# Second layer of a two-layer graph network: gather order on GpSimd and loads moved ahead of the layers' border

## The chip, the core and the metric

The kernel runs on one core of a Trainium2 chip. The time is device microseconds of one execution. A core has five engines with their own instruction streams: PE (TensorE, matrix multiply), DVE (VectorE), ACT (ScalarE), POOL (GpSimd) and SP (SyncE). Here SP issues the plain loads and stores and POOL the gathers (indirect DMAs, which fetch rows by a list of indices). All transfers run on the core's 16 DMA engines. The engines are kept in step by semaphores only.

## The reference

Two layers of a graph network on 50,000 nodes of 128 features and 25,000 edges, whose list is sorted by `dst`:

```
h = max(layernorm(x), 0)
x = x + ((1 + eps) * h + segment_sum(h[src], dst)) @ W + b
h = max(layernorm(x), 0)
m = relu(concat(h[dst], h[src], edge_attr, u) @ W1.T + b1)      # one row an edge
a = segment_sum(m, dst)
x = x + relu(concat(h, a, u) @ W2.T + b2)
```

All is float32. Since the batch index is zero for every node, the parts with `u` are two constant columns.

## The kernel before

The nodes are padded to 50,176 rows and taken in 49 turns (`NB`) of 1024 rows. A search ahead of the layers finds where each half turn's edges begin; a turn has at most 640 edge places, five tiles of 128 (`TILES`), of which four are whole tiles of main edges and one holds the rest of both halves. `PW` (shown by the profile as pair_windows) keeps each turn's source and destination indices for both layers.

The first layer runs over the 49 turns. POOL gathers the rows of x at the edges' sources (XG, line 440), five gathers a turn. PE, DVE and ACT compute the new x, transposed (X1T), and its normalised form h1 (H1). SP stores both to scratch arrays in the chip's memory: x1t at line 382, h1 at line 389. The store of h1 of turn t is issued two passes of SP's loop after that of x1t of the same turn.

The second layer runs over the same 49 turns and needs for each turn t:

- `DB` and `EA`, the destinations of the edges at the end of each half and the edge attributes (`load_window`, SP, lines 397 and 400, in E_SLOTS = 3 buffers);
- `YD`, the turn's own 1024 rows of h1 (`load_h1`, SP, line 407, Y_SLOTS = 3);
- `XR`, the turn's x1t columns, to which the result is added (`load_x1t`, SP, line 413, 2 buffers); the sum is stored to the output at line 426;
- `YG`, the rows of h1 at the edges' sources: five gathers (`fetch_src`, POOL, line 457, E_SLOTS = 3). Any row of h1 may be asked for, so the first one waits until all 49 stores of h1 have landed;
- `YS`, the rows of h1 at the destinations of the four main tiles: four gathers (`fetch_dst`, POOL, line 449, D_SLOTS = 6). They lie in the turn itself, or just behind it, so those of the first six turns are issued when seven turns of h1 are stored, right behind the first layer's gathers.

On PE a pass of the second layer finishes turn i - 1 (lines 745 to 755), makes the messages of turn i (768 and 772) and begins turn i + 1: it transposes the rows of YD (722) and YS (728), takes the tail by a one-hot product (732), and transposes YG (788). `src_made` tells POOL that the YG buffer of a turn is free, `sel_made` that YS, YD and DB are. DVE builds the one-hots (564, 575) and adds XR (582); ACT copies from PSUM.

What sets the order around the change is written out by hand: POOL's list in `fast_pool` and SP's in `fast_sync`. Both engines go through their lists strictly in order, and a wait holds all that follows.

Of the kernel before, what the change touches and what calls it, by code (L numbers as in the profile page):

```python
# [17 lines left out]
NB = -(-N // SUPER)  # L18
# [27 lines left out]
AHEAD, PAIR_SLOTS, X_SLOTS = 6, 8, 4  # L46
# [12 lines left out]
def gnn_kernel(nc, x, pairs, dst, dst_last, eaT, consts, limits, iota, src_col, dst_col, dstf_col, out):  # L59
    h1_dram = nc.dram_tensor("h1_scratch", (ROWS, D), F32, kind="Internal").ap()  # L60
    x1t_dram = nc.dram_tensor("x1t_scratch", (D, ROWS), F32, kind="Internal").ap()
    x1_dram = nc.dram_tensor("x1_scratch", (ROWS, D), F32, kind="Internal").ap()
    agg_dram = nc.dram_tensor("agg_scratch", (ROWS, D), F32, kind="Internal").ap()
    x_chunk, h1_chunk = [t[:, :].rearrange("(t j p) d -> t p j d", j=CHUNKS, p=P) for t in (x, h1_dram)]
    dst_rows = dst.rearrange("(q e) -> q e", e=SEARCH_ROW)

    with ExitStack() as ctx:
# [7 lines left out]
        def sem(name):  # L75
            return sem_stack[-1].enter_context(nc.semaphore(name))
# [29 lines left out]
        def window_start(eng, half):  # L106
            return eng.value_load(starts[0:1, half:half + 1], min_val=0, max_val=E)

        def load_pairs(eng, t, h):
            at = window_start(eng, 2 * t + h)  # L110
            eng.dma_start(PW[:, t, 2 * h:2 * h + 2, :], pairs[bass.ds(at, MAIN), :].rearrange("(c p) w -> p c w", p=P))\
               .then_inc(pair_in[t % PAIR_SLOTS], 16)
            eng.dma_start(PW[REST * h:REST * (h + 1), t, 4, :], pairs[bass.ds(at + MAIN, REST), :])\
               .then_inc(pair_in[t % PAIR_SLOTS], 16)
# [160 lines left out]
        with ExitStack() as scope:  # L275
# [3 lines left out]
            G_SLOTS, S_SLOTS = 3, 3  # L279
# [5 lines left out]
            X1T = fsb("X1T", [P, S_SLOTS, SUPER])  # L285
            H1 = fsb("H1", [P, S_SLOTS, CHUNKS, D])
# [3 lines left out]
            RX = fsb("RX", [P, 2, STATS])  # L290
            NMR = fsb("NMR", [P, 2, STATS])

            Y_SLOTS, E_SLOTS, D_SLOTS = 3, 3, 6
            YD = fsb("YD", [P, Y_SLOTS, CHUNKS, D])
            YG = fsb("YG", [P, E_SLOTS, TILES, D])
            EA = fsb("EA", [P, E_SLOTS, 2, HALF_WINDOW])
# [27 lines left out]
            x1t_ready = sem("x1t_ready")  # L324
            x1_made = sem("x1_made")
            h1_ready = sem("h1_ready")
            x1t_stored = ring("x1t_stored", S_SLOTS)
            h1_stored = ring("h1_stored", S_SLOTS)
# [9 lines left out]
            src_made = sem("src_made")  # L338
            sel_half = sem("sel_half")
            sel_made = sem("sel_made")  # L340
# [21 lines left out]
            def columns(t):  # L362
                return slice(t * SUPER, (t + 1) * SUPER)

            def fast_sync(sp):
                def load_x(t):
                    if t >= X_SLOTS:
                        sp.wait_ge(z_made, t - X_SLOTS + 1)
                    sp.dma_start(XD[:, t % X_SLOTS, :, :], x_chunk[t]).then_inc(x_in[t % X_SLOTS], 16)

                for t in range(1, 3):
                    load_x(t)
                for t in range(2, AHEAD):
                    for h in range(2):
                        load_pairs(sp, t, h)
                for i in range(NB + 3):
                    if i + 3 < NB:
                        load_x(i + 3)
                    t = i - 1
                    if 0 <= t < NB:  # L380
                        sp.wait_ge(x1t_ready, t + 1)
                        sp.dma_start(x1t_dram[:, columns(t)], X1T[:, t % S_SLOTS, :]).then_inc(x1t_stored[t % S_SLOTS], 16)
                    if i + AHEAD < NB:
                        for h in range(2):
                            load_pairs(sp, i + AHEAD, h)
                    t = i - 3
                    if t >= 0:
                        sp.wait_ge(h1_ready, t + 1)
                        sp.dma_start(h1_chunk[t], H1[:, t % S_SLOTS, :, :]).then_inc(h1_stored[t % S_SLOTS], 16)

                def load_window(t):
                    if t >= E_SLOTS:
                        sp.wait_ge(sel_made, t - E_SLOTS + 1)
                        sp.wait_ge(msg_made, t - E_SLOTS + 1)
                    for h in range(2):
                        at = window_start(sp, 2 * t + h)
                        sp.dma_start(DB[:, t % E_SLOTS, h, :],
                                     dst[bass.ds(at + MAIN, REST)].rearrange("(a e) -> a e", a=1).partition_broadcast(P))\
                          .then_inc(db_in[t % E_SLOTS], 16)
                        sp.dma_start(EA[:, t % E_SLOTS, h, :], eaT[:, bass.ds(at, HALF_WINDOW)])\  # L400
                          .then_inc(ea_in[t % E_SLOTS], 16)

                def load_h1(t):
                    if t >= Y_SLOTS:
                        sp.wait_ge(sel_made, t - Y_SLOTS + 1)
                    sp.wait_ge(h1_stored[t % S_SLOTS], stored_of(t))
                    sp.dma_start(YD[:, t % Y_SLOTS, :, :], h1_chunk[t]).then_inc(yd_in[t % Y_SLOTS], 16)

                def load_x1t(t):
                    if t >= 2:  # L410
                        sp.wait_ge(out_ready, t - 1)
                    sp.wait_ge(x1t_stored[t % S_SLOTS], stored_of(t))
                    sp.dma_start(XR[:, t % 2, :], x1t_dram[:, columns(t)]).then_inc(xr_in[t % 2], 16)

                for t in range(2):
                    load_window(t)
                    load_h1(t)
                    load_x1t(t)
                for i in range(-1, NB + 1):
                    if 2 <= i + 3 < NB:  # L420
                        load_window(i + 3)
                        load_h1(i + 3)
                    t = i - 1
                    if 0 <= t < NB:
                        sp.wait_ge(out_ready, t + 1)
                        sp.dma_start(out[:, columns(t)], XR[:, t % 2, :]).then_inc(out_stored[t % 2], 16)
                    t = i
                    if 2 <= t < NB:
                        sp.wait_ge(out_stored[t % 2], 16 * (t // 2))
                        load_x1t(t)  # L430
                for s in range(2):
                    sp.wait_ge(out_stored[s], 16 * len(range(s, NB, 2)))

            def fast_pool(pool):
                for t in range(NB):
                    pool.wait_ge(pair_in[t % PAIR_SLOTS], 64 * (t // PAIR_SLOTS + 1))
                    if t >= G_SLOTS:
                        pool.wait_ge(he_made, t - G_SLOTS + 1)
                    for c in range(TILES):
                        nc.gpsimd.indirect_dma_start(  # L440
                            out=XG[:, t % G_SLOTS, c, :], out_offset=None, in_=x,
                            in_offset=bass.IndirectOffsetOnAxis(ap=PW[:, t, c, 0:1], axis=0))\
                            .then_inc(g_in[t % G_SLOTS], 16)
                    nc.gpsimd.tensor_scalar(rel[:, t, :], PW[:, t, :, 2].bitcast(F32), float(t * SUPER), None,
                                            ALU.subtract).then_inc(rel_ready, 1)

                def fetch_dst(t):
                    for c in range(4):
                        nc.gpsimd.indirect_dma_start(  # L449
                            out=YS[:, t % D_SLOTS, c, :], out_offset=None,  # L450
                            in_=h1_dram[0:min(t + 2, NB) * SUPER, :],
                            in_offset=bass.IndirectOffsetOnAxis(ap=PW[:, t, c, 1:2], axis=0))\
                            .then_inc(ys_in[t % D_SLOTS], 16)

                def fetch_src(t):
                    for c in range(TILES):
                        nc.gpsimd.indirect_dma_start(  # L457
                            out=YG[:, t % E_SLOTS, c, :], out_offset=None, in_=h1_dram,
                            in_offset=bass.IndirectOffsetOnAxis(ap=PW[:, t, c, 0:1], axis=0))\
                            .then_inc(yg_in[t % E_SLOTS], 16)  # L460

                for s in range(S_SLOTS):
                    pool.wait_ge(h1_stored[s], 16 * len(range(s, D_SLOTS + 1, S_SLOTS)))
                for t in range(D_SLOTS):
                    fetch_dst(t)
                for s in range(S_SLOTS):
                    pool.wait_ge(h1_stored[s], 16 * len(range(s, NB, S_SLOTS)))
                for t in range(NB):
                    if t >= E_SLOTS:
                        pool.wait_ge(src_made, t - E_SLOTS + 1)  # L470
                    fetch_src(t)
                    u = t + D_SLOTS - 1
                    if D_SLOTS <= u < NB:
                        pool.wait_ge(sel_made, u - D_SLOTS + 1)
                        fetch_dst(u)

            def fast_vector(dve):
                def pair_stats(t, k, rows):
# [655 lines left out]
```

## Time and profile before

| what | us |
|---|---|
| median of 3 runs | 1035.79 (1034.94 to 1038.21) |
| the profiled execution | 1033.14 |
| its span, first to last instruction | 1031.0 |
| busy of the span: PE, POOL, ACT, DVE | 938.3, 699.7, 635.5, 549.5 |
| mean granted clock of TensorE | 0.984 |

The first layer's last h1 store is issued at about 436 us and the second layer's first gather of source rows at 439.5 us of the span, so the border between the layers lies a little before the middle. An engine's busy share is not yet a bound: waits are read beside it, since an engine may be busy nearly all the time and still be let go by another. The time of a gather on POOL is that of its issue; its rows land later, and the profile shows the landing only by who waits for it.

### The profile page before, as it was taken

The page shows a single profiled execution, that of the slowest core. Times are in us where ns is not written, and L with a number is a line of the kernel's source. Part 1 is how long each engine was busy: PE and PEld are TensorE (multiplying, and loading weights), DVE is VectorE, ACT ScalarE, POOL GpSimd, SP SyncE. Part 2 cuts the span into 40 slices and gives each one's busy share as a digit, 9 for nine tenths or more (in the row PEclk, how much of TensorE's full clock was granted, in tenths as well). Part 3 has the DMA queues.
Part 4 walks back from the last instruction along what each step waited for, and adds up shares of the span by engine and source line. Part 5 has one row for each costly group of instructions (what it writes and reads, how often), then busy time and mean ns, then how long its engine had stood idle before and what let it go on. Part 6 is the DMA issues. An engine that isn't in the chain of part 4 may idle for free.

```text
span 1031.0 us, 16823 instructions
## 1 busy us (share of the span) xinstructions
PE 938.3 (91%) x4861; PEld 655.3 (64%) x4861; DVE 549.5 (53%) x1653; ACT 635.5 (62%) x1377; POOL 699.7 (68%) x743
## 2 busy tenths in 40 slices
PE   0599999999999999659999999999999999999997
PEld 0466666666666666436766766666666666666674
DVE  3799999999999999312222232232222322222322
ACT  0499999999999999714444444444444444444443
POOL 2777666666666667467777777777777777777710
PEclk9999999999999999959999999999999999999999
DMA  4569888888888887576877677777777776786762
GB/s 116 131 196 253 242 253 235 241 239 251 233 245 233 251 248 223 188 195 151 248 230 211 200 218 233 236 209 206 228 241 207 208 211 214 225 231 212 213 198 103
DMA packets 259740, 221.80 MB, mean 215 GB/s; under 512 B 66220, under 2 KB 229488, under 8 KB 259648
## 3 DMA queue, kind: packets, MB, share of 16 engines
q1 hardware_dynamic: 236464, 175.10, 57.9%
q0 software_dynamic: 22144, 45.40, 15.6%
q8 instruction: 40, 0.66, 0.3%
q14 instruction: 52, 0.43, 0.1%
q10 hardware_dynamic: 1040, 0.22, 0.1%
HBM read 143.56 MB, written 77.07 MB: 214 GB/s over the span
## 4 chain that ended last, share of the span: by engine, by line
PE 39%; POOL 35%; issue 12%; ACT 6%; DMA 4%; DVE 1%; POOLq 0%; ACTq 0%
POOL YG L457 20%; POOL YS L449 14%; PE ps L696 11%; PE ps L709 9%; ACT X1T L638 5%; PE pw L688 5%; PE ps L704 4%; DMA YG<-h_scratch,pair_windows 4%; PE ps L700 2%; PE ps L750 2%; PE pw L772 2%; PE ps L745 1%; POOL XG L440 1%; PE pw L788 1%; ACT H L613 1%
## 5 line engine op out<-in xcount | busy, mean ns | idle before, releaser
L440 POOL DMA_INDIRECT XG<-in_x_dram,pair_windows x245 | 244.3, 997 | 126.1 <-issue 73.4
L457 POOL DMA_INDIRECT YG<-h_scratch,pair_windows x245 | 247.4, 1010 | 87.5 <-issue 72.6
L449 POOL DMA_INDIRECT YS<-h_scratch,pair_windows x196 | 191.3, 976 | 62.2 <-issue 59.3
L582 DVE TENSOR_TENSOR XR<-ZR,XR 128x1024 f32<-128x1024 f32 x49 | 60.1, 1227 | 281.4 <-DMA XR<-x1t_scratch 248.7
L601 ACT ACTIVATE H<-XD,NMR,RX 128x128 f32<-128x128 f32 x392 | 163.9, 521 | 3.1 <-DVE NMR L508 3.1
L648 ACT ACTIVATE ZR<-ps,c_cols 128x1024 f32<-128x1024 f32 x49 | 54.5, 1113 | 166.6 <-PE ps L755 166.6
L613 ACT ACTIVATE H<-pw,NMR,RX 128x128 f32<-128x128 f32 x392 | 141.7, 473 | 1.1 <-DVE NMR L508 1.1
L696 PE MATMUL ps<-OH,HE 128*128 128x368 f32 (+1 forms) x392 | 126.0, 465 | 0.0
L750 PE MATMUL ps<-OH,M 128*128 128x368 f32 (+1 forms) x392 | 124.0, 459 | 0.0
L750 PEld LDWEIGHTS ps<-OH,M 128*128 128x128 f32 x392 | 74.5, 190 | 55.9 <-issue 23.4
L564 DVE TENSOR_SCALAR OHT<-DB,consts_sb 128x64 f32<-128x64 f32 x98 | 21.9, 272 | 155.7 <-DMA DB<-in_dst_dram 150.0
L709 PE MATMUL ps<-RT,w0s 128*128 128x512 f32 x196 | 97.1, 618 | 1.4 <-ACT RT L623 0.5
L745 PE MATMUL ps<-H1T,consts_sb 128*128 128x512 f32 x196 | 94.9, 606 | 0.0
L696 PEld LDWEIGHTS ps<-OH,HE 128*128 128x128 f32 x392 | 71.8, 193 | 33.3 <-issue 1.6
L528 DVE TENSOR_SCALAR OH<-iota_n,rel,RX 128x368 f32<-128x368 f32 (+2 forms) x245 | 92.4, 444 | 0.0
L654 ACT ACTIVATE MSGT<-pw,c_cols 128x512 f32<-128x512 f32 x49 | 33.7, 687 | 95.1 <-PE pw L772 95.1
L722 PE MATMUL ps<-consts_sb,YD 128*128 128x128 f32 x392 | 71.3, 277 | 16.2 <-DMA YD<-h_scratch 15.4
L575 DVE TENSOR_SCALAR OH<-iota_n,rel 128x368 f32<-128x368 f32 (+2 forms) x245 | 79.7, 390 | 0.0
L722 PEld LDWEIGHTS ps<-consts_sb,YD 128*128 128x128 f32 x392 | 51.6, 144 | 42.4 <-issue 41.3
L680 PEld LDWEIGHTS ps<-consts_sb,H 128*128 128x128 f32 x392 | 46.4, 143 | 43.9 <-issue 25.3
L479 DVE BATCH_NORM_STATS2 ST<-pw 128x6 f32<-128x256 f32 x196 | 69.7, 418 | 5.5 <-PE pw L688 5.5
L479 DVE BATCH_NORM_STATS2 ST<-XD 128x6 f32<-128x256 f32 x196 | 69.1, 414 | 4.7 <-issue 4.7
(94 smaller groups left out, 1571.8 us busy)
## 6 DMA issues: line engine op xcount, KB each, us to landing
XD<-in_x_dram SPq DMA_DIRECT2D x49, 512.0 KB, 4.3
x1t_scratch<-X1T SPq DMA_DIRECT2D x49, 512.0 KB
h_scratch<-H SPq DMA_DIRECT2D x49, 512.0 KB
YD<-h_scratch SPq DMA_DIRECT2D x49, 512.0 KB, 6.0
XR<-x1t_scratch SPq DMA_DIRECT2D x49, 512.0 KB
out_dram<-XR SPq DMA_DIRECT2D x49, 512.0 KB, 7.0
EA<-in_eaT_dram SPq DMA_DIRECT2D x98, 160.0 KB
XG<-in_x_dram,pair_windows POOLq DMA_INDIRECT x245
```

The source lines that it names most:

```text
L440: nc.gpsimd.indirect_dma_start(out=XG[:, t % G_SLOTS, c, :], out_offset=None, in_=x, in_offset=bass.IndirectOffsetOnAxis(ap=PW[:, t, c, 0: ...
L449: nc.gpsimd.indirect_dma_start(out=YS[:, t % D_SLOTS, c, :], out_offset=None, in_=h1_dram[0:min(t + 2, NB) * SUPER, :], in_offset=bass.Ind ...
L457: nc.gpsimd.indirect_dma_start(out=YG[:, t % E_SLOTS, c, :], out_offset=None, in_=h1_dram, in_offset=bass.IndirectOffsetOnAxis(ap=PW[:, t, ...
L479: return nc.vector.bn_stats(ST[:, t % 2, 2 * k:2 * k + 2, :].rearrange("p a b -> p (a b)"), rows)
L528: last = nc.vector.tensor_scalar(onehot_of(q, c), nodes_of(c), rel[:, t, c:c + 1], RX[:, q, s:s + 1], ALU.is_equal, ALU.mult)
L601: last = nc.scalar.activation(H[:, q, j, :], XD[:, t % X_SLOTS, j, :], ACT.Relu, bias=NMR[:, q, j:j + 1], scale=RX[:, q, j:j + 1])
L613: last = nc.scalar.activation(H1[:, t % S_SLOTS, j, :], ps[2 + t % 2][:, j * D:(j + 1) * D], ACT.Relu, bias=NMR[:, q, 14 + j:15 + j], scal ...
L696: nc.tensor.matmul(to[:, lo:hi], HE[:, q, c, :], OH[:, q, OH_AT[c]:OH_AT[c + 1]], start=False, stop=False, skip_group_check=True)
L709: last = nc.tensor.matmul(ps[1][:, at], w0s[:, :], RT[:, at], start=False, stop=True, skip_group_check=True)
L722: last = nc.tensor.matmul(turned[:, j * P:(j + 1) * P], h1, ident, is_transpose=True, start=True, stop=True, skip_group_check=True)
L745: nc.tensor.matmul(z[:, at], w2[0], H1T[:, t % 2, at], start=True, stop=False, skip_group_check=True)
L750: nc.tensor.matmul(z[:, lo:hi], M2[:, c * P:(c + 1) * P], OH[:, t % 2, OH_AT[c]:OH_AT[c + 1]], start=False, stop=False, skip_group_check=True)
```

## The change

Three things change, all in the order of issues; each transfer that was made is still made once.

- D_SLOTS goes from 6 to 8: YS has eight buffers, and the destination rows of eight turns are gathered right behind the first layer's gathers, when nine turns of h1 are stored. From then on the rows of turn t + 8 follow the source rows of turn t + 3.
- POOL gathers the source rows of turns 0, 1 and 2 one behind the other, before any further destination rows. In each later step it waits for `src_made` of turn t, gathers the source rows of turn t + 3, waits for `sel_made` of turn t and gathers the destination rows of turn t + 8.
- SP's functions are defined ahead of the first layer's loop. In its last passes the loop now also issues the edge windows of turns 0 and 1 (pass 46), h1 of turn 0 (pass 47) and of turn 1 (pass 48), and x1t of turn 0 with the edge window of turn 2 (pass 49). h1 of turn 2 and x1t of turn 1 follow behind the loop.

```diff
--- before.py
+++ after.py
@@ -290,7 +290,7 @@
             RX = fsb("RX", [P, 2, STATS])
             NMR = fsb("NMR", [P, 2, STATS])
 
-            Y_SLOTS, E_SLOTS, D_SLOTS = 3, 3, 6
+            Y_SLOTS, E_SLOTS, D_SLOTS = 3, 3, 8
             YD = fsb("YD", [P, Y_SLOTS, CHUNKS, D])
             YG = fsb("YG", [P, E_SLOTS, TILES, D])
             EA = fsb("EA", [P, E_SLOTS, 2, HALF_WINDOW])
@@ -368,6 +368,30 @@
                         sp.wait_ge(z_made, t - X_SLOTS + 1)
                     sp.dma_start(XD[:, t % X_SLOTS, :, :], x_chunk[t]).then_inc(x_in[t % X_SLOTS], 16)
 
+                def load_window(t):
+                    if t >= E_SLOTS:
+                        sp.wait_ge(sel_made, t - E_SLOTS + 1)
+                        sp.wait_ge(msg_made, t - E_SLOTS + 1)
+                    for h in range(2):
+                        at = window_start(sp, 2 * t + h)
+                        sp.dma_start(DB[:, t % E_SLOTS, h, :],
+                                     dst[bass.ds(at + MAIN, REST)].rearrange("(a e) -> a e", a=1).partition_broadcast(P))\
+                          .then_inc(db_in[t % E_SLOTS], 16)
+                        sp.dma_start(EA[:, t % E_SLOTS, h, :], eaT[:, bass.ds(at, HALF_WINDOW)])\
+                          .then_inc(ea_in[t % E_SLOTS], 16)
+
+                def load_h1(t):
+                    if t >= Y_SLOTS:
+                        sp.wait_ge(sel_made, t - Y_SLOTS + 1)
+                    sp.wait_ge(h1_stored[t % S_SLOTS], stored_of(t))
+                    sp.dma_start(YD[:, t % Y_SLOTS, :, :], h1_chunk[t]).then_inc(yd_in[t % Y_SLOTS], 16)
+
+                def load_x1t(t):
+                    if t >= 2:
+                        sp.wait_ge(out_ready, t - 1)
+                    sp.wait_ge(x1t_stored[t % S_SLOTS], stored_of(t))
+                    sp.dma_start(XR[:, t % 2, :], x1t_dram[:, columns(t)]).then_inc(xr_in[t % 2], 16)
+
                 for t in range(1, 3):
                     load_x(t)
                 for t in range(2, AHEAD):
@@ -387,37 +411,19 @@
                     if t >= 0:
                         sp.wait_ge(h1_ready, t + 1)
                         sp.dma_start(h1_chunk[t], H1[:, t % S_SLOTS, :, :]).then_inc(h1_stored[t % S_SLOTS], 16)
-
...
-                for t in range(2):
-                    load_window(t)
-                    load_h1(t)
-                    load_x1t(t)
-                for i in range(-1, NB + 1):
-                    if 2 <= i + 3 < NB:
+                    if i == NB - 3:
+                        load_window(0)
+                        load_window(1)
+                    if NB - 2 <= i < NB:
+                        load_h1(i - NB + 2)
+                    if i == NB:
+                        load_x1t(0)
+                        load_window(2)
+                load_h1(2)
+                load_x1t(1)
+
+                for i in range(NB + 1):
+                    if 3 <= i + 3 < NB:
                         load_window(i + 3)
                         load_h1(i + 3)
                     t = i - 1
@@ -465,14 +471,14 @@
                     fetch_dst(t)
                 for s in range(S_SLOTS):
                     pool.wait_ge(h1_stored[s], 16 * len(range(s, NB, S_SLOTS)))
-                for t in range(NB):
-                    if t >= E_SLOTS:
-                        pool.wait_ge(src_made, t - E_SLOTS + 1)
+                for t in range(E_SLOTS):
                     fetch_src(t)
-                    u = t + D_SLOTS - 1
-                    if D_SLOTS <= u < NB:
-                        pool.wait_ge(sel_made, u - D_SLOTS + 1)
-                        fetch_dst(u)
+                for t in range(NB - E_SLOTS):
+                    pool.wait_ge(src_made, t + 1)
+                    fetch_src(t + E_SLOTS)
+                    if t + D_SLOTS < NB:
+                        pool.wait_ge(sel_made, t + 1)
+                        fetch_dst(t + D_SLOTS)
 
             def fast_vector(dve):
                 def pair_stats(t, k, rows):
```

In POOL's list, this is what stands behind the first layer's last gather in the program before (YS destination rows, YG source rows):

```order
L449 DMA YS<-h1_scratch,pair_windows 128x128 [waits h1_stored2,h1_stored1,h1_stored0]
L449 DMA YS<-h1_scratch,pair_windows 128x128 x23
L457 DMA YG<-h1_scratch,pair_windows 128x128 [waits h1_stored2,h1_stored1,h1_stored0]
L457 DMA YG<-h1_scratch,pair_windows 128x128 x9
L449 DMA YS<-h1_scratch,pair_windows 128x128 [waits sel_made]
L449 DMA YS<-h1_scratch,pair_windows 128x128 x3
L457 DMA YG<-h1_scratch,pair_windows 128x128 x5
```

And in the changed one:

```order
L455 DMA YS<-h1_scratch,pair_windows 128x128 [waits h1_stored2,h1_stored1,h1_stored0]
L455 DMA YS<-h1_scratch,pair_windows 128x128 x31
L463 DMA YG<-h1_scratch,pair_windows 128x128 [waits h1_stored2,h1_stored1,h1_stored0]
L463 DMA YG<-h1_scratch,pair_windows 128x128 x14
L463 DMA YG<-h1_scratch,pair_windows 128x128 [waits src_made]
L463 DMA YG<-h1_scratch,pair_windows 128x128 x4
L455 DMA YS<-h1_scratch,pair_windows 128x128 [waits sel_made]
L455 DMA YS<-h1_scratch,pair_windows 128x128 x3
```

31 more YS issues follow the first one in place of 23, all ahead of the wait for the last h1 stores; behind it 15 YG issues stand together, where there were ten, then five more once PE is done with those of turn 0, and only then a YS group.

In SP's list, the second place, this is what stands in the program before from the last store of x1t on (the last three h1 stores, and the first half of turn 0's edge window):

```order
L382 DMA x1t_scratch<-X1T 128x1024 [waits x1t_ready]
L389 DMA h1_scratch<-H1 128x8x128 [waits h1_ready] x3
L107 TENSOR_LOAD starts
L107 ISA x2
L397 ISA
L397 DMA DB<-in_dst_dram 128x64
L400 REGISTER_ALU
L400 DMA EA<-in_eaT_dram 128x320
```

And in the changed one:

```order
L406 DMA x1t_scratch<-X1T 128x1024 [waits x1t_ready]
L413 DMA h1_scratch<-H1 128x8x128 [waits h1_ready]
L393 DMA XR<-x1t_scratch 128x1024 [waits x1t_stored0]
L107 TENSOR_LOAD starts
L107 ISA x2
L377 ISA
L377 DMA DB<-in_dst_dram 128x64
L380 REGISTER_ALU
L380 DMA EA<-in_eaT_dram 128x320
...
L380 DMA EA<-in_eaT_dram 128x320
L413 DMA h1_scratch<-H1 128x8x128 [waits h1_ready] x2
L387 DMA YD<-h1_scratch 128x8x128 [waits h1_stored2]
```

The load of XR and the edge window of turn 2, in two halves, now stand between the third last store of h1 and the last two, and YD of turn 2 right behind these. The edge windows of turns 0 and 1 and the first two loads of YD stand further ahead, between the stores of passes 46 to 48. For each half of a window a register is loaded with the place, then DB and EA are issued, as before.

## Rows read from the trace of the kernel before

**Rows 1.** Chain of the work that ended last, shares of the span by line.

```profile
POOL YG L457 20%; POOL YS L449 14%; PE ps L696 11%; PE ps L709 9%; ACT X1T L638 5%; PE pw L688 5%; PE ps L704 4%; DMA YG<-h_scratch,pair_windows 4%; PE ps L700 2%; PE ps L750 2%; PE pw L772 2%; PE ps L745 1%; POOL XG L440 1%; PE pw L788 1%; ACT H L613 1%
```

**Rows 2.** Waits of the whole span: who, for whom, us in total, times, longest.

```profile
POOL YG L457 <- issue: 72.6, 238, 0.3
...
PE pw L788 <- DMA YG<-h_scratch,pair_windows: 16.7, 21, 2.6
PE ps L722 <- DMA YD<-h_scratch: 15.4, 1, 15.4
POOL YG L457 <- DMA h_scratch<-H: 13.1, 1, 13.1
...
POOL YS L449 <- PE pw L732: 2.9, 1, 2.9
```

**Rows 3.** Timeline, PE: start, duration, what; in brackets the idle time before.

```profile
450.44 1.33 PE L788 MATMUL pw<-consts_sb,YG 128*128 128x128 f32 x5 [2.64 <-DMA YG<-h_scratch,pair_windows]
...
462.31 0.72 PE L788 MATMUL pw<-consts_sb,YG 128*128 128x128 f32 x5
...
473.46 0.71 PE L788 MATMUL pw<-consts_sb,YG 128*128 128x128 f32 x5
...
484.61 0.71 PE L788 MATMUL pw<-consts_sb,YG 128*128 128x128 f32 x5
...
963.38 0.77 PE L788 MATMUL pw<-consts_sb,YG 128*128 128x128 f32 x5 [0.17 <-DMA YG<-h_scratch,pair_windows]
```

**Rows 4.** Timeline, POOL, around the layers' border and at the end.

```profile
425.43 0.94 POOL L449 DMA_INDIRECT YS<-h_scratch,pair_windows  x1 [0.30 <-issue]
439.51 0.94 POOL L457 DMA_INDIRECT YG<-h_scratch,pair_windows  x1 [13.14 <-DMA h_scratch<-H]
...
454.69 1.00 POOL L449 DMA_INDIRECT YS<-h_scratch,pair_windows  x1 [2.93 <-PE pw L732]
...
957.06 0.94 POOL L457 DMA_INDIRECT YG<-h_scratch,pair_windows  x1 [0.30 <-issue]
...
983.37 0.94 POOL L457 DMA_INDIRECT YG<-h_scratch,pair_windows  x1 [0.30 <-issue]
```

**Rows 5.** Groups by line, POOL, 439.4 to 958.02: count | busy, mean ns | idle before.

```profile
L457 POOL DMA_INDIRECT YG<-h_scratch,pair_windows x225 | 227.2, 1010 | 81.4 <-issue 66.5 <-DMA h_scratch<-H 13.1 <-PE pw L788 1.8
L449 POOL DMA_INDIRECT YS<-h_scratch,pair_windows x172 | 168.0, 977 | 55.1 <-issue 52.1 <-PE pw L732 2.9
```

**Rows 6.** The tile YG: durations in ns, min/median/max.

```profile
L457 POOL DMA_INDIRECT YG<-h_scratch,pair_windows x245: 940/944/1919, 439.5 to 983.4; - x123
```

**Rows 7.** Stretches: length, busy us of each engine, PEclk, DMA share, GB/s.

```profile
430.00:433.00 3.00, 0.55 (x6) 0.31 (x3) 1.94 (x7) 2.38 (x8) 0.00 (x0) 1.00 0.86 295
433.00:436.00 3.00, 0.00 (x0) 0.00 (x0) 0.03 (x1) 2.90 (x8) 0.00 (x0) 0.65 0.75 232
436.00:440.00 4.00, 0.00 (x0) 0.00 (x0) 0.00 (x0) 0.00 (x0) 0.49 (x1) 0.50 0.56 146
```

**Rows 8.** Timeline, SP, at the border.

```profile
429.81 6.54 SPq L389 DMA_DIRECT2D h_scratch<-H  x3
...
440.52 0.59 SPq L413 DMA_DIRECT2D XR<-x1t_scratch  x1
...
444.67 0.42 SPq L407 DMA_DIRECT2D YD<-h_scratch  x1
```

**Rows 9.** Timeline of all engines: an XR addition and the POOL issues beside it.

```profile
470.72 1.23 DVE L582 TENSOR_TENSOR XR<-ZR,XR 128x1024 f32<-128x1024 f32 x1 [2.23 <-ACT ZR L648]
...
471.03 1.73 POOL L457 DMA_INDIRECT YG<-h_scratch,pair_windows  x1 [0.30 <-issue]
...
473.07 0.98 POOL L457 DMA_INDIRECT YG<-h_scratch,pair_windows  x1 [0.30 <-issue]
```

More of the change, by code:

```diff
@@ L369, in load_x @@
                     sp.dma_start(XD[:, t % X_SLOTS, :, :], x_chunk[t]).then_inc(x_in[t % X_SLOTS], 16)
[L371 to L389, printed above, removed]
                 def load_window(t):
@@ L413, in load_x1t @@
                     sp.dma_start(XR[:, t % 2, :], x1t_dram[:, columns(t)]).then_inc(xr_in[t % 2], 16)
-                for t in range(2):
-                    load_window(t)
-                    load_h1(t)
-                    load_x1t(t)
-                for i in range(-1, NB + 1):
-                    if 2 <= i + 3 < NB:
+                for t in range(1, 3):
+                    load_x(t)
+                for t in range(2, AHEAD):
+                    for h in range(2):
+                        load_pairs(sp, t, h)
+                for i in range(NB + 3):
+                    if i + 3 < NB:
+                        load_x(i + 3)
+                    t = i - 1
+                    if 0 <= t < NB:
+                        sp.wait_ge(x1t_ready, t + 1)
+                        sp.dma_start(x1t_dram[:, columns(t)], X1T[:, t % S_SLOTS, :]).then_inc(x1t_stored[t % S_SLOTS], 16)
+                    if i + AHEAD < NB:
+                        for h in range(2):
+                            load_pairs(sp, i + AHEAD, h)
+                    t = i - 3
+                    if t >= 0:
+                        sp.wait_ge(h1_ready, t + 1)
+                        sp.dma_start(h1_chunk[t], H1[:, t % S_SLOTS, :, :]).then_inc(h1_stored[t % S_SLOTS], 16)
+                    if i == NB - 3:
[10 more added lines that the diff above has]
+                    if 3 <= i + 3 < NB:
                         load_window(i + 3)
```

## The prediction

> **What bounds the kernel now.** I read the page's chain of waits first, because it follows the work that ended last. Its largest lines are the two gathers that POOL (GpSimd) issues in the second layer, YG (source rows) with 20% and YS (destination rows) with 14% of the span [rows 1]. So the second layer is not simply PE's (TensorE's), although PE is busy in nearly all of its slices. The table of waits shows why both look full. POOL waited between its YG issues 238 times, but never longer than 0.3 us, which is its own step from one issue to the next; only two waits of POOL in this layer are real, 13.1 us for the last h1 store and 2.9 us once for PE. PE waited for YG 21 times, 16.7 us in all [rows 2]. An engine that never waits and is waited for is the bound.
>
> How far behind POOL is, PE's timeline tells. Turn 1 transposes its source rows at 462.31, turn 2 at 473.46, turn 3 at 484.61: 11.15 us a turn while PE waits for nothing. Turn 44 does so at 963.38, after a wait for YG [rows 3]. At 11.15 us a turn it would stand at 462.31 + 43 x 11.15 = 941.8. So POOL (with one short dip of the clock in it) cost PE 963.4 - 941.8 = 21.6 us.
>
> POOL's side of it: from the first YG issue at 439.51 to the end of the one at 957.06 (958.00), which is the last source gather of turn 44, it issued 225 + 172 = 397 gathers [rows 4, 5]. The median one is busy 0.944 us [rows 6], and (66.5 + 52.1 + 1.8) / 396 = 0.304 us lie before the next [rows 5]: a pitch of 1.248 us, 9 x 1.248 = 11.23 us for the nine of a turn. The busy time of all is 227.2 + 168.0 = 395.2 us, against 397 x 0.944 = 374.8: 20.4 us of lengthened issues, or, over some 42 turns, 0.49 us a turn. 11.23 + 0.49 = 11.72 us is POOL's turn, 0.57 more than PE's. After turn 44 no destination rows are left, POOL needs five issues a turn and is done at 984.3 [rows 4], and PE runs the last 1031.0 - 963.4 = 67.6 us at its own pace.
>
> **The change part by part.** *Destination rows eight turns ahead.* Two more turns, 8 gathers, are issued before the layers' border instead of behind it. Behind it src of turn T (T at least 3) had 9T + 1 gathers up to its last one; now it has 9T - 7. That takes 8 x 1.248 = 9.98 us off POOL's path to every one of these turns. Where they go they are free on POOL: the last early gather now ends at 426.37 and POOL then waits 13.14 us [rows 4]; 32 in place of 24 end near 436.4, still ahead of 439.5, when the last store lets POOL go on. If this cover went, the price would be the same 10 us.
>
> *Source rows of three turns first.* Before, the gathers for turn 6 stood between src 1 and src 2 and waited 2.93 us for PE's selection of turn 0 [rows 4]. Now src 2 stands there, which waits for nothing. Of the 2.93 us 0.30 is the normal step; 2.6 us go. The wait that follows (src 3 on PE's src of turn 0) comes after 15 issues, at about 440.8 + 18.7 = 459.5, and PE has done it at 451.8 [rows 3]. Src 4 would come at 470.7, and what it waits for, src of turn 1, is done at 463.0; as POOL's turn is longer than PE's, this distance only grows until PE runs into POOL. Behind these waits only POOL's own gathers queue, so no new wait is late: POOL's pitch is the same, only earlier.
>
> *Edge ranges, h1 and one x1 block loaded during the first layer.* What SP issued after the last h1 store is now partly ahead of it. PE's first wait of the layer, 15.4 us for YD [rows 2], loses its cause, but this alone gains nothing: the next thing PE needs is src of turn 0, at 450.44 [rows 3], which depends on the last h1 store as before. With less on the DMA engines after 440 that gather may land up to 3 us sooner; this helps PE in the first turns, where PE is not behind anything, so I count zero. TensorE is at the half level there (granted clock 0.50 at 436 to 440, 1.2 of 2.4 GHz, after it had stood idle) [rows 7]; PE's early piece of turn 0 is short and it will stand idle again, so I leave that alone.
>
> The price of this part is the last h1 store. Ahead of it SP now issues XR (512 KB) and one edge window (2 x 160 KB of EA, 2 x 32 KB of DB), 0.9 MB, in the same queue. At the 295 and 232 GB/s of the rows of 430 to 433 and 433 to 436 that is 3.0 to 3.9 us. But the DMA engines stood idle there for 0.25 x 3.0 + 0.44 x 4.0 = 2.5 us [rows 7], of which some 2.2 lie before the store has landed. So 3.5 - 2.2 = 1.3 us is what I take. The bounds: nothing, or a gain of 1 us if the store meets a quieter queue; and 3.9 us plus 2.2 us for the 8 moved gathers (8 x 64 KB at 232 GB/s), no idle time used, 6.1 us. On SP itself one window took from 441.11 to 444.67, 3.6 us [rows 8]; between the stores at 429.8 and 436.4 it fits.
>
> *The lengthened issues.* The gather that started at 471.03 while DVE (VectorE) added XR (470.72 to 471.95) took 1.73 us instead of 0.94; the one behind it, started under the one-hots, 0.98 [rows 9]. The Trainium skill, page "SBUF — State Buffer", section "Who interferes with whom", says that a VectorE instruction with two SBUF inputs makes a GpSimd instruction that reads SBUF wait until it is done, but infers that a `tensor_tensor` does not stall the building of a DMA's descriptors. By the first sentence the hold stays, once a turn, and the sum stays as it is; by the second it would not exist, POOL would reach src 44 some 20 us sooner, and PE alone would set the time (first rival below). The row speaks for the first. One XR addition a turn stays one, so I keep 0.49 us a turn.
>
> **The sum.** 9.98 + 2.63 - 1.3 = 11.3 us sooner at src of turn 44, if POOL is still the bound there. It is: src 3 now ends its issue at 439.51 + 1.3 + 20 x 1.248 - 0.3 = 465.5 and lands 5.4 us later (958.00 to 963.38 for turn 44), at 470.9, when PE wants it at 484.6 less at most 3. PE loses this 11 to 14 us of lead at 0.57 a turn in 19 to 25 turns, about turn 25; from there to 44 POOL sets the pace, and the 67.6 us behind it stay. The span goes from 1031.0 to 1019.7, the profiled execution from 1033.14 to 1021.8. That execution is 2.65 us below the median of the runs, so against the median of 1035.79 I forecast 1024.5.
>
> **Rivals.** *PE alone sets the time.* If the holds shrink, or the dips fall into POOL's slack, POOL no longer catches PE by turn 44, and the whole 21.6 us go: 1014.2. It needs 10.3 us less of hold, half of the 20.4; the first turns, where PE runs free as it will more often, show little less of it (issues of 1.73 us there too [rows 9]).
>
> *The border eats it.* If all loads and gathers put before the last store delay it by the full 6.1 us, 6.5 us remain: 1029.3. For no difference the border would have to lose 9.5 us or more, beyond the bound. For it: DMA shares of 0.75 to 0.86 at the stores. Against: it moves only work that the same queue had 10 us later.
>
> *The holds grow, and it is slower.* The place is POOL's issue under the XR addition. PE and DVE now keep 11.15 us for longer while POOL has 11.23, so the addition falls on another part of POOL's pattern. The longest YG issue of before is 1.919 us [rows 6], 0.975 of hold; if each of 43 additions met that, the holds were 41.9 us instead of 20.4, 21.5 more, and the time 1024.5 + 21.5 = 1046. It decides from 0.49 + 11.3 / 43 = 0.75 us a turn. Against it: each hold shifts POOL off the addition, so that full holds cannot follow each other turn by turn.
>
> **How the numbers follow.** The forecast, a gain of 7 to 16 us, gets 0.78; PE alone, 16 to 22 us, 0.09; a border or holds that leave 3 to 7 us, 0.05; leaving less than 3 us, 0.04; slower, 0.04. 0.3%, 3.1 us, is about what can be told from no change here. So faster 0.92, same 0.04, slower 0.04. The range from 1015 to 1031 leaves out most of PE's end and the two worst cases.
>
> **What would show it.** In the changed profile POOL should wait about 3 to 5 us, not 13, before the first YG issue, at 440 to 442, then run 15 YG without the wait of 2.9. PE's waits for YG should be absent in the first twenty turns and come back later, with about half their sum; src of turn 44 should be transposed near 952. If POOL's last gather ends much before 973, or PE never waits for YG, the first rival is right; if the first YG issue comes after 444, the border; if lengthened issues sum to over 30 us, the third. The forecast is wrong in its base if POOL is seen waiting for PE in the middle of the layer.

## The result and the profile after

The changed kernel takes 1023.73 us, the median of six runs (1022.9 to 1027.99), against 1034.59 for six of the kernel before: a ratio of 0.9898, 95% interval 0.9877 to 0.9919. The profiled execution took 1023.2 us, its span is 1021.2. Against the span of before that is 9.8 us less; forecast were 11.3, and 1024.5 us for the time.

The waits, in the form of [rows 2]:

```profile
POOL YG L463 <- issue: 71.6, 235, 0.3
...
PE pw L794 <- DMA YG<-h_scratch,pair_windows: 20.8, 14, 11.8
...
POOL YG L463 <- DMA h_scratch<-H: 6.1, 1, 6.1
```

POOL still never waits in the layer, and PE still waits for it, so POOL is still the bound. Of PE's 20.8 us, 11.8 are one wait, for turn 0; the other 9.0 stand against 16.7 - 2.6 = 14.1 before. POOL's wait for the last h1 store shrank from 13.1 to 6.1 us. POOL's timeline, in the form of [rows 4], shows the last early YS gather, the first YG, the first of turn 3, the first YS behind the border, the last YG of turn 44 and the last one of all:

```profile
435.95 0.95 POOL L455 DMA_INDIRECT YS<-h_scratch,pair_windows  x1 [0.30 <-issue]
442.98 0.94 POOL L463 DMA_INDIRECT YG<-h_scratch,pair_windows  x1 [6.08 <-DMA h_scratch<-H]
...
461.77 0.94 POOL L463 DMA_INDIRECT YG<-h_scratch,pair_windows  x1 [0.30 <-PE pw L794]
...
468.01 0.94 POOL L455 DMA_INDIRECT YS<-h_scratch,pair_windows  x1 [0.30 <-issue]
...
947.17 0.94 POOL L463 DMA_INDIRECT YG<-h_scratch,pair_windows  x1 [0.30 <-issue]
...
973.92 0.94 POOL L463 DMA_INDIRECT YG<-h_scratch,pair_windows  x1 [0.30 <-issue]
```

The 2.93 us wait for PE is gone, and turn 3's source rows are issued from 461.77 instead of 471.03 [rows 9]. But the first YG issue comes 3.5 us later than before, at 442.98. The groups up to turn 44, as in [rows 5]:

```profile
L463 POOL DMA_INDIRECT YG<-h_scratch,pair_windows x225 | 227.3, 1010 | 74.3 <-issue 65.8 <-DMA h_scratch<-H 6.1 <-PE pw L794 2.4
L455 POOL DMA_INDIRECT YS<-h_scratch,pair_windows x164 | 159.6, 973 | 50.0 <-issue 50.0
```

225 + 164 = 389 gathers in place of 397. Their busy time is 386.9 us against 389 x 0.944 = 367.2: 19.7 us of lengthened issues, as before (20.4). On PE, the transposes of source rows of turns 0, 1, 22, 23 and 44, as in [rows 3]:

```profile
450.49 1.33 PE L794 MATMUL pw<-consts_sb,YG 128*128 128x128 f32 x5 [11.80 <-DMA YG<-h_scratch,pair_windows]
...
461.05 0.71 PE L794 MATMUL pw<-consts_sb,YG 128*128 128x128 f32 x5
...
695.18 0.71 PE L794 MATMUL pw<-consts_sb,YG 128*128 128x128 f32 x5
...
707.56 0.77 PE L794 MATMUL pw<-consts_sb,YG 128*128 128x128 f32 x5 [1.07 <-DMA YG<-h_scratch,pair_windows]
...
953.53 0.77 PE L794 MATMUL pw<-consts_sb,YG 128*128 128x128 f32 x5 [0.31 <-DMA YG<-h_scratch,pair_windows]
```

From turn 1 to 22 PE keeps its own pace, (695.18 - 461.05) / 21 = 11.15 us a turn, without the short dip of the clock that before had near turn 10 (granted clock 0.87 from 564 to 568 us and 0.70 from 568 to 572, after PE had waited 1.93 us for YG; 1.00 in the changed kernel). Turn 23 is the first that waits for POOL; the forecast said about turn 25. Turn 44 comes at 953.53, 9.85 us sooner than before, and the rest of the span, 67.6 us, is the same.

The border, as in [rows 7] (the last row is a further stretch) and [rows 8]:

```profile
430.00:433.00 3.00, 1.02 (x8) 0.78 (x8) 1.53 (x5) 2.86 (x9) 2.39 (x3) 1.00 0.83 273
433.00:436.00 3.00, 0.00 (x0) 0.00 (x0) 2.68 (x12) 2.41 (x7) 2.08 (x4) 0.79 0.97 273
436.00:440.00 4.00, 1.83 (x8) 1.68 (x8) 0.00 (x0) 1.08 (x3) 0.90 (x1) 0.50 0.98 304
440.00:443.00 3.00, 0.00 (x0) 0.00 (x0) 0.00 (x0) 0.00 (x0) 0.02 (x1) 0.50 1.12 340
```

```profile
430.27 0.43 SPq L413 DMA_DIRECT2D h_scratch<-H  x1
430.75 1.04 SPq L393 DMA_DIRECT2D XR<-x1t_scratch  x1
...
436.02 1.05 SPq L413 DMA_DIRECT2D h_scratch<-H  x2
437.11 2.51 SPq L387 DMA_DIRECT2D YD<-h_scratch  x1
439.66 1.49 SPq L393 DMA_DIRECT2D XR<-x1t_scratch  x1
```

The DMA engines are nearly full from 433 to 443 (shares of 0.97 to 1.12), where they had been idle for a part of the time (0.56 to 0.86 before). SP's timeline shows one cause that the merged row of before hid. There the three stores stood in one row of 6.54 us; the second of them was issued at 432.22:

```profile
432.22 0.36 SPq L389 DMA_DIRECT2D h_scratch<-H  x1
```

Now SP issues XR and the edge window between the first and the second, and the second store goes out at 436.02, together with the third. Two stores, 1 MB, are then under way at once, with the loads before and behind them in the same queue.

### The profile page after: what moved, and what is told of

Its sections match the earlier page's. It is cut to its first block, busy times and chain, and to the rows that moved or that the text cites. A ratio compares the mean times of both kernels' runs of the same rounds, so it can differ in the third digit from the quotient of the medians.

```text
span 1021.2 us, 16823 instructions
## 1 busy us (share of the span) xinstructions
PE 932.3 (91%) x4861; PEld 651.6 (64%) x4861; DVE 550.4 (54%) x1653; ACT 635.7 (62%) x1377; POOL 699.7 (69%) x743
## 4 chain that ended last, share of the span: by engine, by line
PE 40%; POOL 34%; issue 11%; ACT 6%; DMA 4%; DVE 1%; POOLq 0%; ACTq 0%
POOL YG L463 20%; POOL YS L455 13%; PE ps L702 11%; PE ps L715 9%; ACT X1T L644 5%; PE pw L694 5%; PE ps L710 4%; DMA YG<-h_scratch,pair_windows 3%; PE pw L778 2%; PE ps L706 2%; PE ps L756 2%; PE ps L751 1%; POOL XG L446 1%; PE pw L794 1%; ACT H L619 1%
```

## The experiments

Eight further kernels were run, each timed against the kernel before. All numbers below are of their profiled executions, except the ratios and where a median is named. A profiled execution can lie some us off the median of its kernel (order_d6's 4.9 us below, sp_only's 2.4 us above), so the account goes by the first YG issue and the hold, and the ratio has the last word on the time. "YG of turn 44 issued" is the end of its last issue. "Hold" is the busy time of POOL's issues from the first YG to the last of turn 44, less 0.944 us for each.

| kernel | first YG issue | YG of turn 44 issued | hold | turn 44 on PE | span | ratio to before (95%) |
|---|---|---|---|---|---|---|
| before | 439.51 | 958.01 | 20.4 | 963.38 | 1031.0 | 1 |
| changed | 442.98 | 948.12 | 19.7 | 953.53 | 1021.2 | 0.9898 (0.9877 to 0.9919) |
| pool_only | 439.51 | 946.80 | 21.8 | 952.35 | 1020.0 | 0.9885 (0.9865 to 0.9906) |
| sp_only | 442.69 | 960.52 | 22.4 | 967.20 | 1034.8 | 0.9994 (0.9974 to 1.0014) |
| order_d6 | 441.64 | 945.84 | 18.7 | 950.61 | 1019.2 | 0.9911 (0.9888 to 0.9934) |
| old_order_d8 | 443.25 | 951.07 | 22.3 | 965.13 | 1032.7 | 0.9994 (0.9971 to 1.0016) |
| border_clear | 441.10 | 947.37 | 20.8 | 952.73 | 1020.4 | 0.9876 (0.9857 to 0.9894) |
| no_add | 442.98 | 931.23 | 2.8 | 941.29 | 1007.6 | 0.9742 (0.9725 to 0.9760) |
| split_add | 444.30 | 938.48 | 8.7 | 944.20 | 1012.0 | 0.9783 (0.9764 to 0.9801) |
| split_add_border | 439.90 | 935.74 | 10.4 | 941.77 | 1009.6 | 0.9763 (0.9745 to 0.9780) |

**POOL's part alone (pool_only).** The kernel before, whose `fast_sync` stays, with

```diff
-            Y_SLOTS, E_SLOTS, D_SLOTS = 3, 3, 6
+            Y_SLOTS, E_SLOTS, D_SLOTS = 3, 3, 8
...
-                for t in range(NB):
-                    if t >= E_SLOTS:
-                        pool.wait_ge(src_made, t - E_SLOTS + 1)
+                for t in range(E_SLOTS):
                     fetch_src(t)
...
+                for t in range(NB - E_SLOTS):
+                    pool.wait_ge(src_made, t + 1)
+                    fetch_src(t + E_SLOTS)
...
```

> Only POOL's part of the change (eight YS buffers, source rows of three turns first); SP loads as in the kernel before. Theory (source rows come sooner on POOL, SP's part costs 3.5 us at the border): the first YG issue is back at 439.5 to 440.5 us, the 2.93 us wait is gone, span about 1018 to 1019, 2.5 to 3.5 us below the changed kernel (1021.2), although PE waits about 15 us for the first YD again. Rival (the early loads help PE at the border): the span is 3 or more above the changed kernel's, since PE's wait for YD is back.

```profile
439.51 0.94 POOL L457 DMA_INDIRECT YG<-h_scratch,pair_windows  x1 [3.19 <-DMA h_scratch<-H]
```

```profile
PE ps L722 <- DMA YD<-h_scratch: 14.9, 1, 14.9
PE pw L788 <- DMA YG<-h_scratch,pair_windows: 11.7, 11, 4.0
...
POOL YG L457 <- DMA h_scratch<-H: 3.2, 1, 3.2
```

The first YG issue is where it was before, although 32 gathers now run up to the border, and PE's long wait for YD is there too. The span is 1.2 us below that of the changed kernel, less than the theory said because the hold is 2.1 us larger in this execution. The times do not tell the two apart (intervals overlap); that PE's first wait is worth nothing, they do tell: the rival asked for 3 us more.

**SP's part alone (sp_only).** The changed kernel with POOL's old list, as in the diff of old_order_d8 below, and

```diff
-            Y_SLOTS, E_SLOTS, D_SLOTS = 3, 3, 8
+            Y_SLOTS, E_SLOTS, D_SLOTS = 3, 3, 6
```

> Only SP's part (edge windows, h1 of turns 0 and 1 and one x1 block during the first layer); POOL's list and its six YS buffers as before. Theory: the first YG issue moves from 439.5 to about 442.5, POOL stays the bound to turn 44 and the span grows by 2 to 3.5 us over the kernel before (1031.0), to 1033 to 1034.5. Rival: taking away PE's 15.4 us wait for YD shortens the span to 1028 or less.

```profile
442.69 0.94 POOL L463 DMA_INDIRECT YG<-h_scratch,pair_windows  x1 [15.77 <-DMA h_scratch<-H]
...
455.17 1.01 POOL L455 DMA_INDIRECT YS<-h_scratch,pair_windows  x1 [0.30 <-issue]
```

The border's cost is shown: the first YG issue is 3.2 us late with 24 early gathers as well, so the eight further ones (0.3 us between this and the changed kernel) have little to do with it. What the theory missed is the total: there is no loss in time, 0.9994. The first destination group, which in the kernel before waited 2.93 us for PE [rows 4], now finds PE done, at 455.17, and goes on at once. In the old order the late border was paid out of that wait. The profiled span is 3.8 us longer than before: POOL is 2.5 us later at turn 44, 2.0 of it hold, and PE transposes 6.68 us after POOL's issue in place of 5.37: its granted clock was 0.77 from 930 to 935 us, where it had waited 2.17 us for YG.

**New order, six buffers (order_d6).**

```diff
-            Y_SLOTS, E_SLOTS, D_SLOTS = 3, 3, 8
+            Y_SLOTS, E_SLOTS, D_SLOTS = 3, 3, 6
```

> The changed kernel with six YS buffers in place of eight, so 24 destination gathers ahead of the border as before, and destination rows of turn t + 6 behind the source rows of turn t + 3. Theory (the order does it: source rows of turn T stand behind 9T - 7 gathers whichever number of buffers there is): the destination gathers end with turn 46 instead of 44, two turns more at POOL's pace, 2 x 0.57 = 1.1 us: span about 1022 to 1023. Rival (the eight gathers moved ahead of the border are the gain, as the prediction put it): they come back behind the border, 8 x 1.248 = 10 us, span about 1031.

```profile
950.61 0.77 PE L794 MATMUL pw<-consts_sb,YG 128*128 128x128 f32 x5 [0.48 <-DMA YG<-h_scratch,pair_windows]
962.70 0.77 PE L794 MATMUL pw<-consts_sb,YG 128*128 128x128 f32 x5 [0.72 <-DMA YG<-h_scratch,pair_windows]
973.90 0.75 PE L794 MATMUL pw<-consts_sb,YG 128*128 128x128 f32 x5
```

The gain is there without one more early gather: 0.9911, and an interval that overlaps the changed kernel's. By the medians it is 9.0 us, against 10.9 of the changed kernel, so a loss of an us or two by the smaller number of buffers is not excluded. On POOL's path to turn 44 the 9.98 us are there in full, once the border and the hold of this execution are taken out (the sum stands in the next section). The rows are PE's transposes of turns 44, 45 and 46: PE waits for YG at turn 45 too, where the changed kernel had its last wait at turn 44, and no more from turn 46 on. So POOL is the bound for a turn longer; two were expected. The cost of that, by the rates 0.6 to 1.1 us, does not show in the spans beside the other differences, a border and a hold that were 1.3 and 1.0 us smaller here.

**Old order, eight buffers (old_order_d8).** The changed kernel with

```diff
-                for t in range(E_SLOTS):
+                for t in range(NB):
+                    if t >= E_SLOTS:
+                        pool.wait_ge(src_made, t - E_SLOTS + 1)
                     fetch_src(t)
-                for t in range(NB - E_SLOTS):
...
+                    u = t + D_SLOTS - 1
+                    if D_SLOTS <= u < NB:
+                        pool.wait_ge(sel_made, u - D_SLOTS + 1)
+                        fetch_dst(u)
```

> The changed kernel with POOL's old order behind the border (source rows of turn t, then destination rows of turn t + 7), but eight YS buffers and 32 destination gathers ahead of it. Theory (the order does it): source rows of turn T again stand behind 9T + 1 gathers, the wait of 2.9 us for PE is back; only the end of the destination gathers comes two turns sooner, 1.1 us, and the border costs 3 to 3.5: span 1032 to 1034. Rival (the eight early gathers are the gain): 10 us less than before and 3.5 for the border, span about 1024.5.

```profile
443.25 0.95 POOL L463 DMA_INDIRECT YG<-h_scratch,pair_windows  x1 [6.25 <-DMA h_scratch<-H]
...
455.75 1.03 POOL L455 DMA_INDIRECT YS<-h_scratch,pair_windows  x1 [0.30 <-issue]
```

```profile
942.78 0.77 PE L794 MATMUL pw<-consts_sb,YG 128*128 128x128 f32 x5
```

No gain: 0.9994, against a rival that asked for some 0.99. Eight gathers fewer stand behind the border, and that alone is worth nothing that can be measured. The table's 951.07 does not speak against it: the destination rows end with the step of turn 41 here, so POOL has the same 389 gathers behind it at turn 44 as in the changed kernel. Turn 42 is the last that has all T - 1 groups ahead of it, and the row shows it on PE: 942.78, against 940.51 before and 930.40 in the changed kernel. From there PE runs at its own pace to turn 44 at 965.13. The wait of 2.9 us is absent here too, for the reason told at sp_only.

**The loads behind the last store (border_clear).**

```diff
-                    if i == NB:
-                        load_x1t(0)
-                        load_window(2)
+                sp.wait_ge(h1_stored[(NB - 1) % S_SLOTS], stored_of(NB - 1))
+                load_x1t(0)
+                load_window(2)
                 load_h1(2)
                 load_x1t(1)
```

> The changed kernel, but SP waits until the last h1 store has landed before it loads x1 of turn 0, the edge window of turn 2, h1 of turn 2 and x1 of turn 1; the windows of turns 0 and 1 and h1 of turns 0 and 1 stay in the first layer. Theory (these loads in the same queue hold the last stores up): the first YG issue moves from 442.98 back to about 440, and the span with it, 1021.2 to about 1018. Rival (the eight further gathers, or SP's time for the earlier windows, delay the border): the first YG issue stays at 442 to 443.5 and the span at 1021.

```profile
436.95 0.94 POOL L455 DMA_INDIRECT YS<-h_scratch,pair_windows  x1 [0.30 <-issue]
441.10 0.94 POOL L463 DMA_INDIRECT YG<-h_scratch,pair_windows  x1 [3.21 <-DMA h_scratch<-H]
```

POOL's wait at the border falls from 6.1 to 3.2 us, so these loads are what held the stores up; the windows and h1 loads that stay in the first layer do not. The issue itself comes at 441.10, not at 440, since the first layer was 1.0 us later here (the early gather before it ends at 437.89, in the changed kernel at 436.90). The total does not show it: the ratio's interval overlaps that of the changed kernel. Which of the four loads does the harm was not tried, nor whether it is their traffic or the late issue of the second store, since both go with this edit.

**Without the addition (no_add).** The kernel leaves x of the first layer out of its output, so it shows a cause and is no candidate. ACT and SP wait for the store and the load of a buffer where they waited for the addition.

```diff
...
-                        sp.wait_ge(out_ready, t + 1)
-                        sp.dma_start(out[:, columns(t)], XR[:, t % 2, :]).then_inc(out_stored[t % 2], 16)
+                        sp.wait_ge(z2_kept, t + 1)
+                        sp.dma_start(out[:, columns(t)], ZR[:, t % 2, :]).then_inc(out_stored[t % 2], 16)
...
-                    if 0 <= i - 1:
-                        finish(i - 1)
...
```

> The changed kernel without the addition of XR on VectorE (x of the first layer is not added: SP stores ZR as the output; XR is still loaded). Theory (the lengthened POOL issues are holds by this addition, and after turn 22 POOL's pace with them is the bound): no POOL issue over 1.1 us, the 20 us of holds go, POOL reaches turn 44 ahead of PE, PE keeps 11.15 us a turn to the end: turn 44 is transposed at 461.05 + 43 x 11.15 = 940.5 instead of 953.5, span about 1008. Rival (something else lengthens the issues, the one-hots or the transfers): they stay, span 1020 to 1022.

```profile
L464 POOL DMA_INDIRECT YG<-h_scratch,pair_windows x225 | 214.1, 951 | 74.6 <-issue 67.4 <-DMA h_scratch<-H 6.3 <-PE pw L793 0.9
L456 POOL DMA_INDIRECT YS<-h_scratch,pair_windows x164 | 155.9, 951 | 50.0 <-issue 50.0
```

```profile
941.29 0.71 PE L793 MATMUL pw<-consts_sb,YG 128*128 128x128 f32 x5
```

370.0 us busy for the same 389 gathers: 2.8 us of hold in place of 19.7 (what makes the 2.8 was not tried). PE keeps 11.15 us to the end and turn 44 comes at 941.29; expected was 940.5. So the additions lengthen the issues, and with them gone the layer is PE's.

**The addition in four pieces (split_add).** Each piece adds 256 columns; the first three one-hots of the turn after next stand between them.

```diff
...
+                        elif c < 3 and between >= 0:
+                            add(between, c + 1)
+
+                def add(t, part):
+                    at = slice(part * SUPER // 4, (part + 1) * SUPER // 4)
+                    last = nc.vector.tensor_tensor(XR[:, t % 2, at], ZR[:, t % 2, at], XR[:, t % 2, at], ALU.add)
+                    if part == 3:
+                        last.then_inc(out_ready, 1)
...
```

> The changed kernel with the addition of XR in four pieces of 256 columns, with a one-hot of the turn after next between each two; all is computed. Theory (an issue that starts in the addition waits until the addition's end): the longest hold falls from 1.1 to about 0.25 us, the holds up to turn 44 from 20 to 2 to 6 us, PE is the bound: span 1008 to 1010. Rival (a hold belongs to the whole stretch of addition and one-hots): the holds stay or grow, span 1021 or more.

```profile
472.91 0.41 DVE L581 TENSOR_SCALAR OH<-iota_n,rel 128x368 f32<-128x368 f32 x1
473.14 1.33 POOL L455 DMA_INDIRECT YS<-h_scratch,pair_windows  x1 [0.30 <-issue]
473.23 0.42 DVE L590 TENSOR_TENSOR XR<-ZR,XR 128x256 f32<-128x256 f32 x1
```

The hold falls from 19.7 to 8.7 us and the median time to 1013.75 us. It is not quite the 2 to 6 us expected: the row shows the largest single hold, 1.33 - 0.94 = 0.39 us, where 0.25 was expected. That issue began 0.09 us ahead of a piece and ended at 474.47, 0.82 us after the piece's end; the issue of before that began in the addition ended at 472.76, 0.81 us after its end [rows 9]. So an issue that meets an addition is let go at the addition's end, and has the same 0.8 us still to do. The trace of the changed kernel bears this out for all issues up to turn 44: the 34 that were lengthened by over 0.02 us in an addition (18.0 of the 19.7 us) began 0.05 to 1.04 us after its start and ended 0.81 to 0.83 us after its end; the 34 that were under way when an addition began took no longer than others. POOL catches PE only at turn 37, and 2 us are lost from there on (turn 44 at 944.20, against 462.86 + 43 x 11.15 = 942.3).

**Both (split_add_border).** The two edits together.

> The addition in four pieces and the loads behind the last h1 store together. Theory: with POOL out of the way only PE's start counts; the first YG issue at 440 lets PE start turn 0 up to 3 us sooner, span 1005 to 1008. Rival (once PE is the bound, the border no longer shows): as with the pieces alone, 1008 to 1010.

```profile
435.69 0.94 POOL L455 DMA_INDIRECT YS<-h_scratch,pair_windows  x1 [0.30 <-issue]
439.90 0.94 POOL L463 DMA_INDIRECT YG<-h_scratch,pair_windows  x1 [3.27 <-DMA h_scratch<-H]
```

```profile
941.77 0.77 PE L805 MATMUL pw<-consts_sb,YG 128*128 128x128 f32 x5
```

The median is 1011.64 us (1011.25 to 1012.29), the fastest kernel that computes all: 24 us below the kernel before. The clean border takes 2.1 us off the median of split_add, and the ranges of the runs do not touch; the rival falls, though the span, 1009.6, is over what the theory gave. The theory's reason does not hold either: turn 0's gather landed no sooner against the first layer (PE at 450.88, 21.2 us after the last store of x1t is issued; 451.82 and 20.9 in split_add). What the rows show is POOL's lead, which lasts longer: it catches PE at turn 43 in place of 37, and 1.0 us is lost by turn 44 (941.77, against 461.35 + 43 x 11.15 = 940.8) in place of 2. A hold of 10.4 us was left. Where the rest of the 2.1 us comes from is not shown.

## Why the forecast held, and where it did not

**The bound** was read rightly. POOL's issues set the pace up to turn 44, and what is taken off its list ahead of turn 44 comes off the time: 958.01 to 948.12 on POOL, 963.38 to 953.53 on PE, 1031.0 to 1021.2 in the span. PE's free start, the crossing (turn 23 for about 25) and the unchanged 67.6 us at the end came as described. no_add shows the other side: with POOL out of the way the time stops at PE's 11.15 us a turn.

**The step that failed is the cause of the 9.98 us.** The prediction booked them under "destination rows eight turns ahead", as eight gathers moved ahead of the border. The count 9T - 7 was right for the two edits together, but the second of them makes it. In the old order T - 1 destination groups stand ahead of the source rows of turn T, whichever number of buffers there is: those of turns 6 to T + 4, or of turns 8 to T + 6. In the new one it is T - 3. order_d6 has the gain without the buffers (0.9911), old_order_d8 the buffers without the gain (0.9994). The early gathers only end the destination rows two turns sooner, which is about 1 us by the rates and was not told apart. The source rows of turn T were put ahead of destination rows that are needed three and four turns later (five and six with eight buffers); the number of gathers behind the border was not the matter. The sum was right because both edits came together. That was luck: made for either of them alone, the same working would have been about 10 us off.

**The border was mis-sized.** 1.3 us were booked; the first YG issue came 3.5 us late, 3.2 us in sp_only. Of the 3.47 us in the changed kernel 0.72 lie in the last store's issue, which ended at 437.07 in place of 436.35, and 2.75 in the time from there to POOL's release. The working looked at the queue's bytes and at SP's time between 429.8 and 436.4 and found room, but a store of h1 lies in the middle of that stretch, at 432.22, inside a row of the timeline that merges three. It slipped to 436.02. The first source gather did land sooner, as said (PE at 450.49 although POOL began 3.5 us later), so PE lost nothing by it.

**The two terms of the border are not independent.** 2.6 us were booked for the wait that goes, beside the border's price. sp_only and old_order_d8 show that a border 3 us later removes that wait also in the old order. In the changed kernel the terms add up all the same: -9.98 - 2.63 + 3.47 - 0.7 (hold) = -9.8 us, because POOL there stands behind its own issues only; the table has 948.12 - 958.01 = -9.9. The same sum with their own border and hold gives -11.2 us for pool_only and -12.2 for order_d6, and the table has -11.2 and -12.2.

**The number came nearer than its terms.** The profiled span fell by 9.8 us where 11.3 were forecast. But the median of the kernel before came out at 1034.59 in place of the 1035.79 that the forecast started from, and so 1023.73 lies within 0.8 us of 1024.5. That too is luck.

**PE's wait for YD** was worth nothing, as said: pool_only keeps it (14.9 us) and is no slower.

**The holds** stayed at 0.47 us a turn, and the two rivals that hung on them did not come. The first, PE alone, was put at half of the hold gone; split_add is that case, made on purpose (8.7 us, and nearly PE's pace). The sentence of the Trainium skill, page "SBUF — State Buffer", section "Who interferes with whom", that a VectorE instruction with two SBUF inputs contends with a GpSimd instruction that reads SBUF agrees with the constant 0.8 us between the addition's end and the issue's; its inference that a `tensor_tensor` does not stall a DMA's descriptors does not: without the additions 16.9 of 19.7 us of hold were gone.

## What to carry to other kernels

Where one engine issues for two consumers, count what stands ahead of the row that is wanted next, not how much is left in the list; the deeper buffer did nothing here that could be measured until the order let the urgent rows past. An engine that "never waits" can still be slowed inside its instructions by another: compare each issue's duration with the shortest of its kind before taking its pace as given. And unfold a merged row of the timeline before putting work between its ends.

## What the runs showed of the hardware that was not expected

A POOL gather issue of 128 rows that meets a VectorE addition with both inputs in SBUF ended 0.81 and 0.82 us after the addition's end, for additions of 1.23 and of 0.42 us: a long addition holds longer, and cutting it up pays (hold 19.7 to 8.7 us). Which of the two began first decided in the changed kernel: none of the 34 issues that were under way when an addition began was held. With the pieces, issues that began up to 0.1 us ahead of one were held too. Loads that SP issued around the last two stores raised the time from the end of the last store's issue (437.07) to POOL's release (442.98) to 5.9 us, where before it was 3.2 us (436.35 to 439.51); with these loads behind a wait for the last store it was 3.3 us (437.83 to 441.10 in border_clear). Whether their traffic does it, or that the last two stores go out together, was not separated.
